# Packing two heads' scores into the two row halves of TensorE: six part products instead of nine

### What is the reference?

```python
h = modulate(layernorm(x), shift, scale)
q, k, v = split_heads(h @ w_qkv + b_qkv)           # each (2, 16, 512, 9)
attn = softmax(einsum('bhqd,bhkd->bhqk', q, k) * 9 ** -0.5)
o = einsum('bhqk,bhkd->bhqd', attn, v)             # then merged, projected, gated, added to x
```

### Which lines change?

Only the six products with i + j < 3 of the nine products of parts are kept, so a head takes 54 rows (56 with the maxima). Even heads stand in partitions 0 to 55 and odd heads in 64 to 119; Qs and Ks hold 8 pairs where they held 16 heads. A maximum unit is now two tiles of both heads of a pair, and TensorE's order is two maxima (lower half, upper half), two scores, two maxima, two scores. The DRAM layout of the parts is sorted by parity, part, column and head; it takes seven writes for four. A piece is loaded by 18 transfers (6 of keys, 12 of queries) where it was 6; there are two pieces per half of the batch where there were three or four. GpSimd's queue issues the queries of the even halves of the batch (with ScalarE for a part of the first piece), and in the first block it does so before it loads the other weights and splits q and k of the second half. A pair's maxima are sent by two transfers for one. The diff, cut to its core:

```diff
 EPS = 1e-6
 SCALE = HD ** -0.5
 PARTS = 3
-PAIRS = PARTS * PARTS * HD
-MROW = PAIRS
+TERMS = tuple((i, j) for i in range(PARTS) for j in range(PARTS - i))
+MROW = len(TERMS) * HD
 MPARTS = 2
...
 LATE_FROM = 8
-
-
-
-
-PIECES = (((0, G), (G, 2 * G), (2 * G, NH)), tuple((h, h + G) for h in range(0, NH, G)))
-PIECES_AT = (((0, 1), (0, 3), (1, 1), (1, 3)), ((1, 3), (2, 0), (2, 2), (3, 0)))
...
     return u if u is not None and u < B * NH else None
 
 
-def tiles_of(stage):
-
-    return stage[3:5] if stage[0] == "max" and len(stage) > 3 else (0, NT)
+def tile_of(u, k4):
+
+    return k4 % 2, 2 * (u % 2) + k4 // 2
 
 
 def turns_pair(stage):
 
-    if stage[0] not in ("max", "slot") or tiles_of(stage)[1] < NT:
+    if stage[0] not in ("max", "slot"):
         return None
     u = stage[2] if stage[0] == "max" else NT * stage[2] + stage[3] + UNIT_LEAD
...
 
 
 
-        qk_dram = nc.dram_tensor("qk_parts", (B * L, 2, PARTS, HD * NH, N), BF16, kind="Internal").ap()
+        qk_dram = nc.dram_tensor("qk_parts", (B * L, 2, 2, PARTS * HD, NP, N), BF16, kind="Internal").ap()
         mod_dram = nc.dram_tensor("modulation", (L, 3, B, 2, C), F32, kind="Internal").ap()
...
         hT = {"a": [sb("hTa", [P, N])] * B, "b": [sb(f"hTb{b}", [P, N]) for b in range(B)]}
         hS = {"a": [sb("hSa", [ROWS, N], BF16)] * B, "b": [sb(f"hSb{b}", [ROWS, N], BF16) for b in range(B)]}
-        Qs = [sb(f"Qs{b}", [P, NH, N], BF16) for b in range(B)]
-        Ks = [sb(f"Ks{b}", [P, NH, N], BF16) for b in range(B)]
+        Qs = [sb(f"Qs{b}", [P, NP, N], BF16) for b in range(B)]
+        Ks = [sb(f"Ks{b}", [P, NP, N], BF16) for b in range(B)]
+        staged = sb("staged", [P, 3 * N + 9 * N // 2])
+        onesb = sb("onesb", [MPARTS, N], BF16)
         Va = [sb(f"Va{b}", [P, NT, NH, OW]) for b in range(B)]
         prob = sb("prob", [P, 2 * G * N])
...
         cw_ready = sem("cw_ready")
         dve_step = sem("dve_step")
         stored = sem("stored")
+
+        def load_keys(queue, n, piece):
+
+            lo, hi = PIECES[n % B][piece]
+            for q in range(2):
+                for i in range(PARTS):
+                    r = HALF * q + HD * TERMS.index((i, 0))
+                    queue.dma_start(Ks[n % B][r:r + HD * (PARTS - i), lo:hi, :],
+                                    qk_dram[n, 1, q, 0:HD * (PARTS - i), lo:hi, :]).then_inc(qk_in[n][piece], 16)
+
+        def load_queries(queue, n, piece, done, parities=(0, 1)):
+
+            lo, hi = PIECES[n % B][piece]
+            for q in parities:
+                for i, j in TERMS:
+                    r = HALF * q + HD * TERMS.index((i, j))
+                    queue.dma_start(Qs[n % B][r:r + HD, lo:hi, :],
+                                    qk_dram[n, 0, q, HD * i:HD * (i + 1), lo:hi, :]).then_inc(done, 16)
 
         block = ctx.enter_context(nc.Block())
...
 
                     _, l, b, first, last = stage
                     n = B * l + b
-                    parts = qk_dram[n]
-                    main = (HD - 1) * NH
-                    for c, w, r, rows, lo in ((0, 0, 0, main, 0), (1, 1, 0, main, 0),
-                                              (2, 0, 0, NH, main), (2, 1, NH, NH, main)):
-                        if not first <= c < last:
-                            continue
+                    for c in range(first, min(last, 3)):
                         if n == 1:
                             sp.wait_ge(qk_pool, c + 1)
                         else:
                             sp.wait_ge(qk_split, 3 * max(n - 1, 0) + c + 1)
-                        sp.dma_start(parts[w, :, lo:lo + rows, :].rearrange("i r n -> r i n"),
-                                     qkp[n][r:r + rows, c, :, :]).then_inc(qk_out[n], 16)
+                        if c < 2:
+                            for q in range(2):
+                                sp.dma_start(qk_dram[n, c, q].rearrange("(i d) h n -> (d h) i n", i=PARTS)[0:HALF],
+                                             qkp[n][HALF * q:HALF * (q + 1), c, :, :]).then_inc(qk_out[n], 16)
+                        else:
+                            for i_ in range(PARTS):
+                                sp.dma_start(qk_dram[n, :, :, HD * i_ + HD - 1].rearrange("w q h n -> (w q) h n"),
+                                             qkp[n][0:2 * NH, 2, i_, :]).then_inc(qk_out[n], 16)
                 for n, piece in pieces_after(stage):
-                    b, parts = n % B, qk_dram[n]
-                    sp.wait_ge(qk_out[n], 4 * 16)
+                    sp.wait_ge(qk_out[n], QK_WRITES * 16)
                     if n >= B:
                         sp.wait_ge(t_full, scores_ended(n - B))
-                    lo, hi = PIECES[b][piece]
-                    cols, done = slice(lo * N, hi * N), qk_in[n][piece]
-                    src = parts[1].rearrange("j (d h) n -> d j (h n)", h=NH)[:, :, cols]
-                    for i_ in range(PARTS):
-                        r = HD * PARTS * i_
-                        sp.dma_start(Ks[b][r:r + HD * PARTS, lo:hi, :], src).then_inc(done, 16)
-                    src = parts[0].rearrange("i (d h) n -> (i d) (h n)", h=NH)[:, cols]
-                    for j in range(PARTS):
-                        sp.dma_start(Qs[b][j:PAIRS:PARTS, lo:hi, :], src).then_inc(done, 16)
+                    load_keys(sp, n, piece)
+                    if n % B:
+                        load_queries(sp, n, piece, qk_in[n][piece])
                 if stage[0] == "ada" and stage[1:] != (0, 0):
 
                     _, l, part = stage
                     sp.wait_ge(t_free, T_AT[i + 1])
                     sp.dma_start(mod_dram[l, part], mod_row[l, part]).then_inc(mod_out, 16)
                 if stage == ("max", 0, UNIT_LEAD - 1):
+                    sp.wait_ge(ones_in, 32)
+                    for q in range(2):
+                        sp.dma_start(Ks[1][HALF * q + MROW:HALF * q + SROWS, :, :],
+                                     onesb[:, :].unsqueeze(1).to_broadcast([MPARTS, NP, N])).then_inc(ones_in, 16)
                     sp.wait_ge(mod_out, 16 * (3 * L - 1))
...
 
                     n, h = 2 * pair // NH, 2 * pair % NH
                     sp.wait_ge(t_free, T_AT[i + 1])
-                    sp.dma_start(Qs[n % B][MROW:SROWS, h:h + 2, :], mT[:, pair % 2, :]).then_inc(m_in[pair % 4], 16)
+                    for q in range(2):
+                        sp.dma_start(Qs[n % B][HALF * q + MROW:HALF * q + SROWS, h // 2, :],
+                                     mT[MPARTS * NT * q:MPARTS * NT * (q + 1), pair % 2, :]).then_inc(m_in[pair % 4], 16)
 
         @block.gpsimd
...
             split_weights(*WCOLS["qkv0"]).then_inc(w_split, 1)
             pool.wait_ge(w_split, 1)
 
-            pool.wait_ge(nat_ready, 2)
             link(G_.memset(Va[1][:, :, :, :], 0.0))
             G_.memset(Va[1][:, :, :, HD:HD + 1], 1.0).then_inc(v_ready[1], 1)
+            pool.wait_ge(qk_out[0], QK_WRITES * 16)
+            load_queries(pool, 0, 0, q_pool[0][0], (0,))
+            load_queries(pool, 0, 1, q_pool[0][1])
+            pool.wait_ge(nat_ready, 2)
             load_raw("proj0")
             load_raw("gate")
...
                 split_next()
 
             for i, stage in enumerate(SCHED):
+                for n, piece in pieces_after(stage):
+                    if n == B:
+                        pool.wait_ge(qk_out[n], QK_WRITES * 16)
+                        pool.wait_ge(t_full, scores_ended(n - B))
+                        load_queries(pool, n, piece, q_pool[n // B][piece])
                 pair = turns_pair(stage)
                 if pair is not None and 2 * pair >= NH:
...
                     pool.wait_ge(t_free, T_AT[i + 1])
                     if n >= B:
                         pool.wait_ge(t_full, scores_ended(n - B))
-                    pool.dma_start(Qs[n % B][MROW:SROWS, h:h + 2, :], mT[:, pair % 2, :]).then_inc(m_pool[pair % 4], 16)
+                    for q in range(2):
+                        pool.dma_start(Qs[n % B][HALF * q + MROW:HALF * q + SROWS, h // 2, :],
+                                       mT[MPARTS * NT * q:MPARTS * NT * (q + 1), pair % 2, :])\
+                            .then_inc(m_pool[pair % 4], 16)
                     if rest_of:
...
                         heads_first(wstk[:, 0:3 * C], wqk_stk[0][:, :])
+                    if stage == ("turn", 0, 1, "a") and i < WHERE[("max", 0, 0)]:
+                        act.wait_ge(qk_out[0], QK_WRITES * 16)
+                        load_queries(act, 0, 0, qk_in[0][0], (1,))
...
                         ins.then_inc(s_full, 1)
 
                 u = unit_of(stage)
-                first, last = tiles_of(stage)
-                for k4 in range(NT):
-                    if u is not None and first <= k4 < last:
-                        n, h_ = stage[1] + u // NH, u % NH
-                        b = n % B
-                        for piece, (lo, _) in enumerate(PIECES[b]):
-                            if k4 == 0 and h_ == lo:
```

(131 more changed lines are left out.)

2 lines of the change are left out of this document (1 added, 1 removed).

### What did one profiled run look like?

How to read it: one execution, slowest core, us unless ns; L and a number is a source line. 1 busy time by engine, 2 the same in 40 slices (tenths; PEclk the granted TensorE clock), 3 DMA queues, 4 the chain that set the end, 5 groups by cost and what they waited for, 6 DMA issues and landing times.

```text
span 420.0 us, 6271 instructions
## 1 busy us (share of the span) xinstructions
PE 387.5 (92%) x2087; PEld 175.9 (42%) x2087; DVE 295.4 (70%) x835; ACT 220.8 (53%) x441; POOL 99.8 (24%) x182
## 2 busy tenths in 40 slices
PE   8799979999989997999999988789999999988996
PEld 5445312333234232585846635413333333222555
DVE  7964957998987934464499176795988888951743
ACT  1443146787847786505354231335777777687330
POOL 4429995864736200000000001000001010000000
PEclk9999968999989999999999999956999999999999
DMA  7035964459100000000001350000234100000001
GB/s 183 15 106 157 226 110 125 118 147 308 37 2 2 3 0 2 0 2 1 2 0 63 100 167 11 1 0 0 77 88 147 34 2 0 3 0 2 0 2 56
DMA packets 19839, 24.15 MB, mean 58 GB/s; under 512 B 5438, under 2 KB 16083, under 8 KB 19483
## 3 DMA queue, kind: packets, MB, share of 16 engines
q1 hardware_dynamic: 14538, 21.37, 17.0%
q0 software_dynamic: 3808, 1.73, 2.7%
q10 hardware_dynamic: 1460, 0.66, 0.6%
HBM read 19.38 MB, written 4.14 MB: 56 GB/s over the span
## 4 chain that ended last, share of the span: by engine, by line
PE 69%; DVE 19%; ACT 4%; DMA 3%; issue 3%; SPq 1%; DVEq 0%; ACTq 0%
PE bank L1210 13%; PE bank L1376 11%; PE bank L1352 10%; PE bank L1393 9%; PE bank L1336 8%; DVE nmax L997 7%; PE bank L1362 3%; ACT prob L1160 3%; PE bank L1411 2%; PE bank L1339 2%; DMA Qs<-mT 2%; PE bank L1269 2%; PE bank L1303 1%; PE bank L1240 1%; DVE hN L748 1%
## 5 line engine op out<-in xcount | busy, mean ns | idle before, releaser
L997 DVE TENSOR_REDUCE nmax<-bank 128x1 f32<-128x512 f32 x256 | 165.5, 684 | 40.4 <-PE bank L1376 39.6
L1160 ACT ACTIVATE prob<-bank 128x512 f32<-128x512 f32 x256 | 135.5, 602 | 55.4 <-PE bank L1393 48.7
L1376 PE MATMUL bank<-Ks,Qs 81*128 81x512 bf16 x256 | 100.8, 399 | 10.7 <-DVE nmax L997 8.9
L1393 PE MATMUL bank<-Qs,Ks 83*128 83x512 bf16 x256 | 98.7, 398 | 8.8 <-ACT prob L1160 3.8
L1210 PE MATMUL bank<-prob,Va 128*32 128x512 f32 x512 | 72.4, 639 | 0.2
L624 POOL DMA_DIRECT2D Qs<-mT x24 | 13.9, 581 | 242.9 <-ACT mT L1167 208.6
L1376 PEld LDWEIGHTS bank<-Ks,Qs 81*128 81x128 bf16 x256 | 25.6, 100 | 77.6 <-DVE nmax L997 46.7
L1145 ACT ACTIVATE big<-bank 128x512 f32<-128x512 f32 (+1 forms) x46 | 27.5, 597 | 56.9 <-PE bank L1339 56.7
L1352 PE MATMUL bank<-w,big 128*128 128x144 f32 (+1 forms) x320 | 43.8, 303 | 0.4 <-DVE nmax L997 0.4
L1393 PEld LDWEIGHTS bank<-Qs,Ks 83*128 83x128 bf16 x256 | 25.3, 101 | 40.3 <-ACT prob L1160 15.4
L1352 PEld LDWEIGHTS bank<-w,big 128*128 128x128 f32 (+1 forms) x320 | 37.5, 189 | 5.8 <-DVE nmax L997 1.0
(11 more groups left out here) (174 smaller groups left out, 440.9 us busy)
## 6 DMA issues: line engine op xcount, KB each, us to landing
Ks<-qk_parts SPq DMA_DIRECT2D x36, 108.0 KB
Qs<-qk_parts SPq DMA_DIRECT2D x36, 108.0 KB
qk_parts<-prob SPq DMA_DIRECT2D x4, 384.0 KB, 2.6
mod<-modulation SPq DMA_DIRECT2D x5, 288.0 KB, 5.0
Ks<-qk_parts SPq DMA_DIRECT2D x6, 216.0 KB
Qs<-qk_parts SPq DMA_DIRECT2D x6, 216.0 KB
w<-in_L_cond_w_dram SPq DMA_DIRECT2D x3, 432.0 KB, 5.4
w<-in_L_cond_w_dram SPq DMA_DIRECT2D x4, 288.0 KB, 3.3
```

Source lines behind the costliest of these rows:

```text
L997: V.tensor_reduce(nmax[:, half, odd * NT + k:odd * NT + k + 1], bank[:, :], AX.X, ALU.max, negate=True).then_inc(s_free, 1)
L1160: A.activation(probs[:, k % 2, j, :], bank[:, :], ACT.Exp, scale=SCALE).then_inc(t_free, 1)
L1376: M.matmul(bank[:, :], Qs[b][0:MROW, h_, k4 * P:(k4 + 1) * P], Ks[b][0:MROW, h_, :], start=True, stop=True).then_inc(s_full, 1)
L1393: M.matmul(bank[:, :], Ks[b][0:SROWS, h0 + k4, k * P:(k + 1) * P], Qs[b][0:SROWS, h0 + k4, :], start=True, stop=True).then_inc(t_full, 1)
```

### How long did it take before?

| what | value |
|---|---|
| median of 3 runs | 425.62 us (422.73 to 426.15) |
| profiled execution, span | 420.0 us |
| PE / DVE / ACT / POOL busy | 387.5 / 295.4 / 220.8 / 99.8 us |
| chain that ended last | PE 69%, DVE 19%, ACT 4%, DMA 3% |
| maximum matmuls, L1376 | 256, 100.8 us busy |
| reductions of them, L997 | 256, 165.5 us busy |
| score matmuls, L1393 | 256, 98.7 us busy |
| product with V, L1210 | 512, 72.4 us busy |
| granted TensorE clock, 265 to 270 us and 275 to 290 us | 1.00 and 0.50 of 2.4 GHz |

### What was predicted before the run?

In the slots, TensorE and VectorE were taken as coupled by three banks, neither engine full. From 425.6 us, minus 14 for slots and slow slots, plus 8 for issues, about 419; predicted 418 us, range 404 to 431.

### Did it help?

The edit cost 3.3% of the run time.

The changed kernel takes 443.24 us in the median of its 4 runs (438.56 to 448.23) against 424.98 us before: slower, with a ratio of 1.0327 and a 95% interval of 1.0248 to 1.0405. The forecast was 418 us and faster. Two of the four runs, the profiled one (445.98 us) among them, fell in a slower state with a lower mean granted clock (0.923 and 0.908, against 0.946 and 0.940); every ratio here leaves such runs out, so that the changed kernel counts with its other two, 440.50 and 438.56 us, and its trace shows more time at half clock than the ratio holds.

What follows compares the result with a forecast made beforehand.

Steps and rivals of the forecast that it cites:

- the slots: In the 52 slots carrying maxima, two of six starts fall away, about 0.2 us of 3.14: 8 to 10 us saved.
- the slots at half clock: The few slow slots, run at half the granted clock, save over 1 us each: about 5 us.
- later transfers: Cost of GpSimd's and SP's load issues, at the start and in each block: 8 us in the sum.
- The start: 18 GpSimd issues delay its second-half q and k split, and SP behind it, about 9 us; perhaps 3 us come through.
- SP's issues: After the start, SP issues 18 transfers per piece at some 0.7 us, 12 us in a row, stalling each block.
- forecast stall of 2 to 4 us in each block: Wait in each block from SP issuing 18 transfers per piece, 12 us in a row: 2 to 4 us.
- The way to slower: First maxima 9 us late, TensorE idle then half clock, pieces late in both blocks: about 434 us; slower by over 1%, 0.20.

### Why was the prediction wrong?

The prediction was a fall of 14 us, from the slots and the slots at half clock, less 8 us for later transfers: 418 us (its own sum, 425.6 - 14 + 8, gives 419.6). The kernel rose by 3.3%: from 424.98 us to 438.56 and 440.50 in the two runs that this ratio uses, and to 443.24 in the median of all four.

**The main cause is the loads of q that the change gives to GpSimd's queue**: the queries of the first half of the batch, in both blocks. With only these loads put back on SP (and a memset of GpSimd's back behind its old wait), the packed kernel took 426.11 us, 1.0058 of the kernel before (1.0009 to 1.0107), where the changed kernel stands at 1.0327 (1.0248 to 1.0405): about 11 of the 14 us. Step by step: 433.32 us (1.0241) with block 0's queries on SP, 432.22 (1.0180) with the memset back as well, 426.11 (1.0058) with block 1's queries also on SP. The whole is clear of the noise; the memset's step is not.

- **The start: the right mechanism, taken at a third of its size.** The prediction said that 18 issues would put GpSimd's splitting of the second half's q and k 9 us back, of which about 3 would come through. It came 12.4 us later (47.70 for 35.30), as GpSimd also sits in a wait for the parts until 33.8 us, and 10.5 came through to the first score (65.94 for 55.39). With those loads on SP the splitting began at 37.09 us and the first score ran at 57.23. The failed step is the belief that most of the 8.5 us between the sending of the first maxima and the first score before the change was slack. The trace has that transfer in flight all this time: it had landed at 55.30 us before the change and at 65.85 after it, in both kernels 0.09 us ahead of the score. The prediction also took the start up to there as unmoved, but SP's first write of the parts came 4.3 us later (26.50 for 22.21). GpSimd's memset, brought forward, ran beside VectorE's first copies (1.82 us for 0.19), TensorE waited 3.46 us, and the clock fell to half at 18.7 us. With the memset late the copies were back at 0.19, but the clock fell there all the same in three of the four profiled runs (at 16.4 to 17.5 us), so that the memset is not shown to be the reason. What of it is in the time could not be told from the noise.
- **Block 1: a term that was not in the sum.** The prediction counted for block 1 only SP's issues. The first half's 24 queries went through GpSimd in 11.87 us, and TensorE stood idle 3.81 us before the first maximum, until the last of its twelve queries had landed (260.74 us, the maximum at 260.83), and fell to half clock. GpSimd's issue of the twelve took 6.0 us, no longer than SP's of the whole piece (6.4 us), but the last landed 5.5 us after its issue, on SP 1.6 us. Why is open: SP was sending the second piece's keys meanwhile. With these queries on SP the idle time was 0.44 us, and the time fell by 6 us.
- **SP's issues: half as dear as forecast.** The prediction took some 0.7 us each from the kernel before. The smaller transfers cost SP 4.26/12 = 0.36 us, GpSimd 8.99/18 = 0.50. Eighteen on SP took 6.4 us, where the six larger ones of a piece before had taken 4.5 to 4.7. Of the forecast stall of 2 to 4 us in each block, none came in block 0, where TensorE waited for no later piece; in block 1's second half it did come (2.82 us idle in the changed kernel), but not by the issuing: with six of the 18 moved to GpSimd the wait stayed (4.03 us against 3.48). Its cause is open.
- **The slots: the right direction, half the size.** The prediction gave 0.2 us per slot, 8 to 10 us in all. Measured were (12.22 - 11.79)/4 = 0.11 us, at most 5.6 us in 52 slots. Two heads do run together (two maxima in 0.40 us, the time of one). But of the two pairs of maxima in a slot, as the trace shows one, only the first starts together: the second waits for VectorE bank by bank, its two starts were 0.6 us apart, and the tail behind it, through the product with V, is unchanged, as the prediction itself had said. Two starts a slot were forecast as saved; about half of their worth came through.
- **The slots at half clock: the 5 us did not come.** The prediction gave over 1 us for each of them. In block 1 both profiles have the same 17.1 us at half clock (from 273.3 us before, from 295.1 after), and the three slots that hold them took 21.28 us before and 20.05 after: 0.4 us each. Over the whole kernel the clock got worse: 0.940 and 0.946 in the two runs of the ratio, 0.963 in the profiled run before.

Why the packed kernel has the lower clock is open in part. The longest waits were followed by half clock: 3.81 us of idle TensorE at 261 us, 6.82 us before the slow first slots. But four falls in the slots of block 0, 27 us at half clock in all, had idle gaps of only 1.1 to 2.0 us ahead of them. And with the loads off GpSimd the mean clock had a median of 0.947 in ten runs, against 0.963 for the kernel before: 45 us at half clock against 31, by 2 x (1 - clock) x span. Half of that difference, 7 us, is an estimate of what it costs, about as much as the slots' 5.6 us, which the time of that kernel does not show. That TensorE's lighter load drops the clock is neither shown nor excluded: with every maximum run twice in the slots the mean clock was 0.940 to 0.954, but that alone cost 0.38 us a slot (456.36 us), so that its time says nothing on this.

The way to slower that the prediction named (first maxima late, TensorE idle and back at half clock, pieces late in both blocks: 434 us) is close to what happened, save that in block 0 no later piece was waited for; the fault was to take it for the unlikely case and to price its first link at a third.

### What carries over to other kernels?

When a change hands loads to another engine's queue, write down what that engine does next and who waits for that: here 18 issues of half a microsecond ahead of one elementwise step delayed a chain through three engines. A gap between a transfer's sending and its use is slack only if the trace shows the data landed early; else most of a delay passes on, here 10.5 of 12.4 us. And a gain at an in-order engine counts only up to the next instruction that waits for a bank: read in the loop which of the saved starts lies ahead of the wait.

### What did the hardware show?

- Matmuls in different row halves can run beside each other: two of 512 columns in 0.40 us, four in 0.60, where one takes 0.38 to 0.39. The Trainium skill's "TensorE: Matmul & The Clock Gate", in the part on packing small matmuls, says that tiles in different row groups run concurrently, and the trace agrees.
- By the trace's records the halves do not keep the program's order between them: with two lower-half maxima first, the upper-half score that stands third started at 303.73 us, with the first, and the second maximum at 303.95. The same part of the Trainium skill's "TensorE: Matmul & The Clock Gate" has matmuls start strictly in program order; here the measurement differs.
- VectorE's copy of 0.19 us took 1.82 us beside a GpSimd memset of 1.80 us, and 0.19 again once the memset was moved. The Trainium skill's "GPSIMD Engine Reference", Specifications, has GpSimd's SBUF interfaces shared with VectorE; this row agrees.
- A fall of the granted clock after a wait makes the wait dearer than it looks: after 3.81 us of idle TensorE the clock stood at half (1.2 GHz) from 261.0 us for 6.8 us.
